# Clearing of the scatter target moved and split, more row slots, bias products and normalisation of the router experts rearranged

## The diff under test

- `rows_x` and `sums` are filled in four pieces on the SP queue. Piece `i` is issued in the attention, behind the two small DMAs that bring the row maxima of batch `i` into `left_t`. The tile `blank` also comes on the SP queue. GpSimd's first scatter waits for all four pieces.
- The router stage has ten row slots in place of six. They share five semaphores, so a load also waits until the load five before has landed. With this the weights of the next stage are queued behind the eleventh block's load.
- The products of scores and down biases, and the residual sums (now in `xn` itself), come ahead of the blocks.
- At the end every batch is summed, measured and scaled in its own steps, the scaling of a batch behind the measuring of the next one.
- In the experts by token, the router logits of the batch before come ahead of the second expert's down products instead of behind them.

```diff
 @block.sync   (attention)
     sp.dma_start(x_in[:], x_dram[0]).then_inc(x_loaded, 16)
+    sp.dma_start(blank[:], consts["blank"]).then_inc(blank_in, 16)
...
     def invert(i, third):
         sp.wait_ge(nmt_sbuf, i + 1)
         for k in range(2):
             sp.dma_start(left_t[96:99, k, :, :], nm_t[48 * k:48 * k + 48, :]).then_inc(nm_rows, 16)
+        if type(i) is int and i == 0:
+            sp.wait_ge(blank_in, 16)
+        sp.dma_start(g["rows_x"][bass.ds(i * (ROWS // NB), ROWS // NB), :].rearrange("(a p) c -> p a c", p=P),
+                     blank[:].rearrange("p (a c) -> p a c", a=1).broadcast_to([P, ROWS // NB // P, WIDE])).then_inc(g["cleared"], 16)
+        for s in range(2):
+            sp.dma_start(g["sums"][s][bass.ds(i * (SUMS // NB), SUMS // NB), :].rearrange("(a p) c -> p a c", p=96),
+                         blank[0:96, 0:C].rearrange("p (a c) -> p a c", a=1).broadcast_to([96, SUMS // NB // 96, C])).then_inc(g["cleared"], 16)
 @block.scalar (attention)
-    act.dma_start(blank[:], consts["blank"]).then_inc(blank_in, 16)
-    act.wait_ge(blank_in, 16)
-    act.dma_start(g["rows_x"].rearrange("(a p) c -> p a c", p=P), ...).then_inc(g["cleared"], 16)
-    for s in range(2):
-        act.dma_start(g["sums"][s].rearrange("(a p) c -> p a c", p=P), ...).then_inc(g["cleared"], 16)
     act.wait_ge(consts_in, 16 * 10)
 @block.tensor (experts by token)
     for e in range(E):
+        if b and e == 1:
+            logit(b - 1)
         pe.wait_ge(hid_s, b * E + e + 1)
...
-        if b and e == 1:
-            logit(b - 1)
 layer0_experts_by_router_in
-XS, YS = 6, 4
+XS, XI, YS = 10, 5, 4
 @block.sync
     for j in range(BLOCKS):
         if j >= XS:
             sp.wait_ge(added[j % 2], 16 * ((j - XS) // 2 + 1))
             sp.wait_ge(xt_psum, j - XS + 1)
-        sp.dma_start(xb[:, j % XS, :], g["rows_x"][bass.ds(at, P), :]).then_inc(x_in[j % XS], 16)
+        if j >= XI:
+            sp.wait_ge(x_in[j % XI], 16 * (j // XI))
+        sp.dma_start(xb[:, j % XS, :], g["rows_x"][bass.ds(at, P), :]).then_inc(x_in[j % XI], 16)
         if j == XS:
             g["retention"][1](sp)
 @block.vector
+    for b in range(NB):
+        dve.wait_ge(st_psum, b + 2)
+        nc.vector.tensor_tensor(xn[:, b].rearrange("p t c -> p (t c)"), bank(4 + b), xn[:, b].rearrange("p t c -> p (t c)"), ALU.add).then_inc(base_s, 1)
     for j in range(BLOCKS): ...
+    for b in range(NB):
+        tiles = slice(TB * b, TB * b + TB)
+        dve.wait_ge(part_in[b], 32)
+        link(nc.vector.tensor_tensor(part0[:, b], part1[:, b], part0[:, b], ALU.add))
+        link(nc.vector.tensor_tensor(y[:, tiles], xn[:, b], part0[:, b], ALU.add))
+        for n in range(TB * b, TB * b + TB):
+            st = nc.vector.bn_stats(stats[:, n], y[:, n])
+        link(st)
+        for n in range(TB * b, TB * b + TB):
+            ag = nc.vector.bn_aggr(mv[:, n], stats[:, n])
+        link(ag)
+        nc.vector.tensor_scalar(rstd[:, tiles], mv[:, tiles, 1], LN_EPS, None, ALU.add).then_inc(norm.var_s, 1)
+        if b:
+            scale(b - 1)
+    scale(NB - 1)
 @block.tensor
     pe.wait_ge(w_in, 16 * (E + 1))
+    for t in range(NT):
+        mm = nc.tensor.transpose(bank(0, 2)[0:E, t * P:t * P + P], row[:, t, C + 1:C + 1 + E], ident[:])
+    mm.then_inc(st_psum, 1)
+    pe.wait_ge(st_s, 1)
+    for b in range(NB):
+        for t in (2 * b, 2 * b + 1):
+            mm = nc.tensor.matmul(bank(4 + b)[:, t % 2 * C:t % 2 * C + C], score_t[:, t * P:t * P + P], bd[:], start=True, stop=True)
+        mm.then_inc(st_psum, 1)
     pe.wait_ge(small_in, 16 * 10)
     for j in range(2):
         turn(j)
```

More of the change, by code:

```diff
@@ L34 @@
 WIDE = C + 17
+SUMS = NB * T + P
 NEG = -1.0e30
@@ L147, in build @@
         g["rows_x"] = nc.dram_tensor("rows_x", (ROWS, WIDE), F32, kind="Internal").ap()
-        g["sums"] = [nc.dram_tensor(f"sums_{s}", (NB * T + P, C), F32, kind="Internal").ap() for s in range(2)]
+        g["sums"] = [nc.dram_tensor(f"sums_{s}", (SUMS, C), F32, kind="Internal").ap() for s in range(2)]
         g["blank"] = sb("blank", [P, WIDE])
@@ L394, in _ @@
         def _(act):
-            act.dma_start(blank[:], consts["blank"]).then_inc(blank_in, 16)
-            act.wait_ge(blank_in, 16)
-            act.dma_start(g["rows_x"].rearrange("(a p) c -> p a c", p=P),
-                          blank[:].rearrange("p (a c) -> p a c", a=1).broadcast_to([P, ROWS // P, WIDE])).then_inc(g["cleared"], 16)
-            for s in range(2):
-                act.dma_start(g["sums"][s].rearrange("(a p) c -> p a c", p=P),
-                              blank[:, 0:C].rearrange("p (a c) -> p a c", a=1).broadcast_to([P, NB * TB + 1, C])).then_inc(g["cleared"], 16)
             act.wait_ge(consts_in, 16 * 10)
@@ L867, with __init__ @@
 class Norm:
-    def __init__(self, nc, g, sb, out_bank, before, links_before=None):
+    def __init__(self, nc, g, sb, out_bank, before, links_before=None, buffers=True):
         self.nc, self.bank = nc, out_bank
         self.xn, self.xt, self.ident, self.neg_half, self.passed = (g[n] for n in ("xn", "xt", "ident", "neg_half", "passed"))
-        self.y, self.ys = sb("y", [P, TB, C]), sb("ys", [P, TB, C])
-        self.stats, self.mv, self.rstd = sb("stats", [P, TB, 6]), sb("mv", [P, TB, 2]), sb("rstd", [P, TB])
+        if buffers:
+            self.y, self.ys = sb("y", [P, TB, C]), sb("ys", [P, TB, C])
+            self.stats, self.mv, self.rstd = sb("stats", [P, TB, 6]), sb("mv", [P, TB, 2]), sb("rstd", [P, TB])
         self.var_s, self.rstd_s, self.ys_s, self.turn_s, self.xt_s, self.link_s = g["norm_sems"]
@@ L1169, in scatter @@
                 if b == 0:
-                    pool.wait_ge(g["cleared"], 16 * 3)
+                    pool.wait_ge(g["cleared"], 16 * 3 * NB)
                 for n in range(TB * K_TOP):
@@ L1296, in layer0_experts_by_router_in @@
     hidt = sb("hidt", [P, 2, CC, P])
-    y = sb("yw", [P, YS, C])
+    y = sb("yw", [P, NT, C])
     ones3 = cast[0:3, P:2 * P]
     score_t = sb("score_t", [E, NT * P])
-    base, part0, part1 = (gu_flat[:, NB * T * 2 * i:NB * T * 2 * (i + 1)].rearrange("p (b t c) -> p b t c", b=NB, t=TB) for i in range(3))
+    part0, part1 = (gu_flat[:, NB * T * 2 * i:NB * T * 2 * (i + 1)].rearrange("p (b t c) -> p b t c", b=NB, t=TB) for i in range(2))
     part = (part0, part1)
-    norm = Norm(nc, g, sb, bank(6), 2)
+    norm = Norm(nc, g, sb, bank(6), 2, buffers=False)
     stats, mv, rstd = sb("norm_stats", [P, NT, 6]), sb("norm_mv", [P, NT, 2]), sb("norm_rstd", [P, NT])
-    x_in = [sem(f"x_in_{n}") for n in range(XS)]
+    x_in = [sem(f"x_in_{n}") for n in range(XI)]
     added = [sem(f"added_{n}") for n in range(2)]
@@ L1348, in weigh @@
                     act.wait_ge(added[j % 2], 16 * ((j - YS) // 2 + 1))
-                act.wait_ge(x_in[j % XS], 16 * (j // XS + 1))
+                act.wait_ge(x_in[j % XI], 16 * (j // XI + 1))
                 nc.scalar.activation(y[:, j % YS], bank(6 + j % 2)[:, 0:C], ACT.Copy,
                                      scale=xb[:, j % XS, bass.ds(e + (C + 1), 1)]).then_inc(y_s, 1)
+            act.wait_ge(st_psum, 1)
+            nc.scalar.copy(score_t[:], bank(0, 2)[0:E, :]).then_inc(st_s, 1)
             for j in range(2):
@@ L1362, in _ @@
                 weigh(j)
-            act.wait_ge(st_psum, 1)
-            nc.scalar.copy(score_t[:], bank(0, 2)[0:E, :]).then_inc(st_s, 1)
             for b in range(NB):
@@ L1375, in turn @@
                 nc.vector.tensor_copy(hidt[:, j % 2].rearrange("p k t -> p (k t)"), bank(4 + j % 2)[:, 0:CC * P]).then_inc(ht_s, 1)
+            for b in range(NB):
+                dve.wait_ge(st_psum, b + 2)
+                nc.vector.tensor_tensor(xn[:, b].rearrange("p t c -> p (t c)"), bank(4 + b),
+                                        xn[:, b].rearrange("p t c -> p (t c)"), ALU.add).then_inc(base_s, 1)
             for j in range(BLOCKS):
@@ L1389, in _ @@
             turn(BLOCKS - 1)
[L1390 to L1410, removed]
+            link = Link(dve, link_s, 4 * NB, 0)
+            def scale(b):
+                dve.wait_ge(norm.rstd_s, norm.before + b + 1)
                 for t in range(TB):
@@ L1412, in _ @@
                     n = TB * b + t
-                    sc = nc.vector.tensor_scalar(xn[:, b, t], base[:, b, t], mv[:, n, 0:1], rstd[:, n:n + 1], ALU.subtract, ALU.mult)
+                    sc = nc.vector.tensor_scalar(xn[:, b, t], y[:, n], mv[:, n, 0:1], rstd[:, n:n + 1], ALU.subtract, ALU.mult)
                 sc.then_inc(norm.ys_s, 1)
+            for b in range(NB):
[12 more added lines that the diff above has]
+                    scale(b - 1)
@@ L1423, in _ @@
                 pool.indirect_dma_start(g["sums"][j % 2], at, y[:, j % YS, :], None, compute_op=ALU.add).then_inc(added[j % 2], 16)
-            pool.wait_ge(norm.var_s, norm.before + NB)
-            nc.gpsimd.tensor_tensor(rstd[:], rstd[:], neg_half[:, 0:NT], ALU.pow).then_inc(norm.rstd_s, NB)
+            for b in range(NB):
```

(13 more changed lines are left out.)

## The program it belongs to

```python
x = _layernorm(x + _L0_attn_ref(x, ...))
x = _layernorm(x + _L0_xattn_ref(x, token_ids, ctx, ctx, ctx))
x = _layernorm(x + _L0_ffn_ref(x, ...))        # 16 experts, top 4
x = _layernorm(x + _L1_attn_ref(x, ...))
x = _layernorm(x + _L1_xattn_ref(4, 256, 256, w, u, x, ctx))
x = _layernorm(x + _L1_ffn_ref(x, ...))

def _L0_ffn_ref(x, router_weight, router_bias, gate_up_proj, gate_up_proj_bias, down_proj, down_proj_bias):
    logits = x @ router_weight.T + router_bias
    top_val, top_idx = jax.lax.top_k(logits, 4)
    top_val = jax.nn.softmax(top_val, axis=-1)
    router_scores = jnp.zeros_like(logits).at[jnp.arange(T)[:, None], top_idx].set(top_val)
    gate_up = jnp.einsum('th,ehd->etd', x, gate_up_proj) + gate_up_proj_bias[:, None, :]
    gate = jnp.minimum(gate_up[..., ::2], 7.0)
    up = jnp.clip(gate_up[..., 1::2], -7.0, 7.0)
    glu = gate * jax.nn.sigmoid(gate * 1.702)
    out = jnp.einsum('etd,edh->eth', (up + 1.0) * glu, down_proj) + down_proj_bias[:, None, :]
    return (out * router_scores.T[:, :, None]).sum(axis=0)
```

## Where the time went without the edit

| | before |
|---|---|
| median of 3 runs | 1146.98 us (1139.4 to 1149.39) |
| profiled execution | 1148.98 us, span 1147.2 us |
| busy in the span | PE 749.2 us, DVE 612.5, ACT 307.7, POOL 182.6 |
| DMA `rows_x<-blank` | one of 19656.0 KB, 79.6 us from issue to landing |
| DMA `sums<-blank` | two of 1152.0 KB, 47.7 us |
| DMA `l0a_eye`, `l0a_wo` (constants, SP queue) | 512.0 KB, 8.9 us; 256.0 KB, 8.9 us |
| DMA `l0f_xb<-rows_x` | 47 of 136.5 KB, median 2.1 us |
| granted TensorE clock, mean | 0.76 |

### Profiler output for the unedited kernel

One profiled execution on the slowest core, in us unless ns is written; L12 is line 12 of the kernel. 1 busy time (PEld: TensorE's weight loads), 2 busy tenths in 40 slices (PEclk: granted clock), 3 DMA queues, 4 the chain that ended last, 5 costly groups with the idle time before them and its releaser, 6 DMA issues. The chain is left out here.

```text
span 1147.2 us, 16325 instructions
## 1 busy us (share of the span) xinstructions
PE 749.2 (65%) x5441; PEld 544.6 (47%) x5441; DVE 612.5 (53%) x1695; ACT 307.7 (27%) x723; POOL 182.6 (16%) x153
## 2 busy tenths in 40 slices
PE   0006767986996899794994468898883775111176
PEld 0004456765875777683883234444453544000065
DVE  1005897695669677512677122222234787688623
ACT  0013555215712750401331122222222211001100
POOL 0002020020002000000036223333340000122300
PEclk9998676567656955856897689999996887555588
DMA  9990000000000000002922254434444200000001
GB/s 280 281 292 32 21 1 1 1 1 23 2 1 3 11 1 2 12 2 78 397 88 84 64 123 67 64 66 67 62 61 132 83 1 0 0 0 0 1 0 37
DMA packets 62080, 70.09 MB, mean 61 GB/s; under 512 B 5552, under 2 KB 56224, under 8 KB 62000
## 3 DMA queue, kind: packets, MB, share of 16 engines
q1 hardware_dynamic: 32768, 35.78, 9.6%
q10 hardware_dynamic: 20928, 22.63, 7.6%
q0 software_dynamic: 8304, 10.64, 5.8%
HBM read 34.62 MB, written 34.17 MB: 60 GB/s over the span
## 5 line engine op out<-in xcount | busy, mean ns | idle before, releaser
L1382 DVE TENSOR_SCALAR l0f_uc<-ps 128x256 f32<-128x256 f32 x47 | 20.0, 425 | 152.7 <-PE ps L1444 152.7
L1423 POOL DMA_INDIRECT sums<-l0f_yw,l0f_xb x47 | 72.8, 1550 | 145.1 <-ACT l0f_yw L1350 127.0
L1444 PE MATMUL ps<-l0f_wgu,l0f_xbt 128*128 x188 | 95.8, 633 | 0.0
L670 POOL COPY l0a_right<-l0a_left 128x512 bf16<-128x512 bf16 x24 | 24.1, 1050 | 305.9 <-DVE l0a_left L519 305.9
L805 PE MATMUL ps<-l0a_u,l0a_e_t 32*32 32x16 f32 (+2 forms) x768 | 69.9, 210 | 2.0 <-ACT l0a_u L456 2.0
L612 DVE TENSOR_TENSOR l0a_invt<-l0a_inv,l0a_low 128x110 f32<-128x110 f32 (+35 forms) x244 | 67.3, 318 | 2.1
L801 PE MATMUL ps<-l0a_u,l0a_e_t 128*32 128x16 f32 x512 | 57.4, 217 | 6.7 <-ACT l0a_u L456 6.2
L805 PEld LDWEIGHTS ps<-l0a_u,l0a_e_t 32*32 32x32 f32 (+2 forms) x768 | 54.7, 141 | 9.6 <-issue 5.0
L702 PE MATMUL ps<-ident,l0a_x_in 128*128 128x128 f32 x16 | 4.4, 429 | 83.5 <-ACT l0a_identb L404 83.5
L542 DVE TENSOR_REDUCE l0a_rowmax<-ps 128x2 f32<-128x512 f32 x64 | 44.2, 691 | 23.8 <-PE ps L748 23.2
L448 ACT ACTIVATE l0a_e_nat<-ps,l0a_negmax 128x256 f32<-128x256 f32 (+1 forms) x128 | 51.8, 452 | 10.9 <-DVE l0a_negmax L548 10.8
(11 more groups left out here) (362 smaller groups left out, 1746.6 us busy)
## 6 DMA issues: line engine op xcount, KB each, us to landing
rows_x<-blank ACTq DMA_DIRECT2D x1, 19656.0 KB, 79.6
l0f_wgu<-in_L_ffn_gate_up_proj SPq DMA_DIRECT2D x8, 1024.0 KB, 11.0
l0f_xb<-rows_x SPq DMA_DIRECT2D x47, 136.5 KB, 2.1
l0f_wd<-in_L_ffn_down_proj SPq DMA_DIRECT2D x8, 512.0 KB, 11.1
sums<-blank ACTq DMA_DIRECT2D x2, 1152.0 KB, 47.7
l0f_wgu<-sums SPq DMA_DIRECT2D x8, 256.0 KB, 4.8
l1m_wv<-in_L_ffn_w_v SPq DMA_DIRECT2D x1, 2048.0 KB, 9.9
l1m_wo<-in_L_ffn_o_weights SPq DMA_DIRECT2D x1, 2048.0 KB, 15.3
```

What stands on the lines that cost most here:

```text
L1423: pool.indirect_dma_start(g["sums"][j % 2], at, y[:, j % YS, :], None, compute_op=ALU.add).then_inc(added[j % 2], 16)
L1444: mm = nc.tensor.matmul(bank(j % 2), xbt[:, j % 2, k, :], gu_flat[:, bass.ds(e * (4 * F) + k * 2 * F, 2 * F)], start=False, stop=(k == CC ...
```

## Measured

Run time went down by 8.6%.

The changed kernel takes 1048.37 us (median of 10 runs, 1042.43 to 1051.41) against 1147.04 us of the kernel before (10 runs): ratio 0.9144, 95% interval 0.9117 to 0.9171. The profiled execution took 1045.36 us, its span is 1043.6 us, the mean granted clock 0.746.

A forecast was written before the change was run, and what follows sets the result against it. It took PE to be held by ACT's fill at the start and by late row blocks in the router stage. Gains and costs, 67 - 2 + 24 - 4 + 4 = 89 us, gave 1058 us, range 1046 to 1073.

The forecast's parts named there:

- The start: Kernel start: with the clearing gone from ACT, PE begins at 15 to 17 us, about 67 us off the path.
- The pieces' cost: Attention: four fill pieces of about 20 us on the SP queue cost 0 to 3 us of contention, 2 in the sum.
- The row slots: Router stage: ten slots remove the stall behind the retention weights and most other waits for row blocks, about 24 us gained.
- 7.8 + 1.5 + 15 us: Router stage: 7.8 us stall, 1.5 us lower clock after it, 15 of the other 17.7 us of waits.
- The bias products: Router stage: 5.34 us, mostly under the last scatters; ahead of the blocks partly at the lower clock, costing 4 us.
- The normalisation by batch: Kernel end: PE and ACT turn early batches while DVE works on later ones, one pair of scalings left, 4 us gained.

## Looking back

### Why the prediction was right, and where its terms were off

The forecast was 1058 us, with a range of 1046 to 1073; measured 1048.37 us. The main cause of the gain is that the fill of `rows_x` and `sums` no longer holds ACT's queue at the start: PE's first matmul moved from 83.47 to 13.07 us, 70.4 of the 103.6 us by which the two profiled spans differ. With that part alone the kernel took 1078.29 us against 1137.06. The second cause is the number of row slots: with ten slots alone it took 1100.48 us against 1137.06. Together they remove 5.29% and 3.32% of the time, the whole change 8.56%; the rest of the change gives nothing that can be measured, and one part of it, the bias products moved ahead of the blocks, costs some 5 us.

- **The start (67 us forecast, 70.4 measured).** The reading was that ACT's first work waits behind its own DMA issues, and not behind the constants or the DMA engines. It held. With the whole fill put on SP's queue behind the constants PE still began at 14.70 us, while 22 MB were being moved. PE began 2 to 4 us earlier than the 15 to 17 us estimated, as the last constant came 5.6 us after its issue. The Trainium skill, page "DMA: Bandwidth & Descriptors", section "Issuing engines are not separate DMA queues", says that issues from several engines at once save only the sequencer's own issue time, which is usually small beside the transfer. Here it was not small but nearly the whole transfer: 76.33 us of ACT's queue for fills that landed within 80 us.
- **The pieces' cost (2 us forecast, not to be told from the spread between the traces).** The attention took 452.77 us from PE's first matmul before and 450.62 us after. In the later runs on one chip, from the second batch's input on, it took 447.21 us in the one run with the old fill and 448.70, 449.33 and 451.93 us in three with the pieces, so a cost of up to some 5 us isn't excluded. SP's queue is held 12 to 13 us by each piece, and what stands behind it is wanted later. The pieces are needed, though: with the fill in one go the kernel took 21.5 us more, as PE waited 18.18 us for an input behind it.
- **The row slots (24 us forecast, 36.8 measured).** That a load waits for the scatter six blocks before, and PE for the load, was right; with ten slots alone PE's only waits for rows are those ahead of the first two blocks. For the stall of 7.82 us behind the next stage's weights the depth is enough: with ten slots and those weights back behind the seventh load the time was the same (0.918 of the kernel before, against 0.9144 and 0.9164 for the changed kernel in two comparisons). The step that failed is the size: it took "most of" the recorded waits, 7.8 + 1.5 + 15 us. The recorded waits gave all of it, 26.1 us of PE's idle time, and PE's busy time fell by another 10.7 us. A wait for rows also breaks the overlap of matmuls that otherwise run one into the other, and short ones are not in PE's list of waits: a block with no wait recorded for PE took 3.78 us before, and takes 3.53 after. The list of the weight load, which runs ahead of the matmuls, is nearer: 33.6 us in 34 waits. The right size was to be had from the trace before: the projections of two early blocks, loaded while slots were still free, start at 657.80 and 661.34, 3.54 us apart, and the mean is 207.18 / 47 = 4.41 us; 0.87 us times 47 is 41 us, less the first blocks at the lower clock.
- **The bias products (4 us cost forecast, 6.85 measured at the head).** That they lay under the last scatters where they stood, and that they cost time ahead of the blocks, was right. The step that failed is that they would run only partly at the lower clock. They ran wholly at it: 7.19 us where they had taken 5.34, and the granted clock was 0.50, the level of 1.2 GHz, until 585 us, although PE had been at work since 567.75 with one wait of 1.09 us. They did not warm PE for the blocks either: the first two projections took 3.78 and 2.33 us, where a later one takes 1.98, and 3.78 and 2.43 us in the run with the products put back behind the blocks. That run took 1039.2 us against 1043.86 us on the same chip, and its router stage 179.95 us against 185.07. The Trainium skill, page "TensorE: Matmul & The Clock Gate", section "What's actually happening", says that the throttled state is the default and activity releases it. The trace agrees as far as the clock rises after work begins, from 0.50 to 1.00 at 585 us, but the rise came behind the bias products and not with them.
- **The normalisation by batch (4 us forecast, 0 measured).** The step that failed is what bounds this tail. It is DVE's own work, which the new order leaves much as it was, and not the order of the batches: each batch takes DVE 3.24 us, so the last scaling ends 14.1 us after the first sum and ended 15.4 us after it before. With PE's turns and ACT's copies that makes 1.9 us, and 1.3 us of them go again: the next stage's first issue stood 0.25 us behind the last copy and stands 1.6 us behind it. From the load of the sums to that issue the three traces with the old form have 21.6, 20.5 and 20.4 us, and five with the new one 21.1, 20.7, 20.7, 20.3 and 21.3 us.
- **The router logits of the experts by token (no term in the sum).** From the context load to the first row load the profiles have 105.96 us before and 105.05 after; two other traces without that move have 104.73 and 103.70 us, four with it 103.68 to 104.47. It gives nothing that these traces show.

The measured time lies inside the range because the misses are small beside the sum and partly cancel: 13 us more from the slots, 3 at the start and 4 in the attention (this last within the spread), against 3 more at the head of the router stage and 4 less at its end; 89 us were forecast, the profiled spans differ by 103.6 and the medians by 98.7. There is some luck in it: the median lies 2 us inside the lower end of the range, and the profiled execution, at 1045.36 us, just outside.

What stays open is whether the pieces cost the attention a few us, and what fills the 1.3 us ahead of the next stage. The 1.3 us stood in every trace with the normalisation by batch and in none without it, and no run took it apart.

### What to carry to other kernels

A large fill from one queue is paid by whatever its engine has to do next, and not by the kernel as a whole: look in the timeline for a DMA issue that is tens of us long, and put it behind the last thing on that queue that is wanted soon, in pieces shorter than the time until the next one. A ring of buffers must be deep enough for the whole way round (here product, weighing, scatter, load); what its depth is worth is the mean time of a step less its own work, which can be well over the sum of the waits that the profile lists for the matmuls. Before moving small products to an idle place ahead of a loop, see whether the place where they stand is idle too, and at which clock either place runs.

### What the runs showed of the hardware that was not expected

- Two DMA issues of 1152 KB behind one of 19656 KB held ACT's queue for 76.33 us, and the same work held SP's for 68.94 us in a later run with the fill moved there whole. The same fill on ACT's queue took 79.6 us to land in the trace of the kernel before and 73.9 us in the run with the slots alone, and PE began at 83.47 and 78.03 us, so the gain of moving it differs by 5 us between these traces; whether the chip makes that difference no run shows.
- With PE busy for 9.16 of the 10 us from 570 on, with the bias products and the first blocks' turns, the granted clock stayed at 0.50 (1.2 GHz), and it stayed there until 585 us; from there it was 1.00.
- PE's busy time for the same 47 blocks at nearly the same granted clock (0.96 and 0.98) was 180.56 us with short waits between and 169.84 us without: when rows come late, matmuls that would overlap run one behind the other, and the profile counts that as busy time and not as a wait.
